# Moving one score product ahead of the row-maximum product in every second tile, and one ScalarE copy one tile later

**Profile.** How to read it: one execution, slowest core, us unless ns; L and a number is a source line. 1 busy time by engine, 2 the same in 40 slices (tenths; PEclk the granted TensorE clock), 3 DMA queues, 4 the chain that set the end, 5 groups by cost and what they waited for, 6 DMA issues and landing times.

```text
span 7462.7 us, 194810 instructions
## 1 busy us (share of the span) xinstructions
PE 7168.5 (96%) x55664; PEld 3250.6 (44%) x55664; DVE 4798.9 (64%) x9715; ACT 3937.6 (53%) x7471; POOL 1477.7 (20%) x1750
## 2 busy tenths in 40 slices
PE   2799989999999999999999999999999999899999
PEld 1544434444444444444444444444444433343333
DVE  3477767777777777777777777777777777222222
ACT  0146656666666666666666666666666666300000
POOL 0311112222222222222222222222222201110000
PEclk9889999999999999999999999999999999999999
DMA  3122223232323222232323232323232222321100
GB/s 76 57 60 65 67 59 84 73 84 71 84 74 82 74 80 78 74 84 69 85 72 84 69 84 72 84 75 84 72 84 73 77 56 70 61 43 19 33 18 5
DMA packets 531131, 506.13 MB, mean 68 GB/s; under 512 B 294804, under 2 KB 412255, under 8 KB 529786
## 3 DMA queue, kind: packets, MB, share of 16 engines
q1 hardware_dynamic: 530154, 493.82, 25.5%
HBM read 352.98 MB, written 138.28 MB: 66 GB/s over the span
## 4 chain that ended last, share of the span: by engine, by line
PE 93%; DVE 3%; issue 2%; DMA 1%; SPq 1%; ACT 1%; POOL 0%; DVEq 0%; ACTq 0%; POOLq 0%
PE score L877 20%; PE wsum L888 20%; PE two L869 18%; PE score L1048 9%; PE aux L800 7%; PE aux L838 5%; PE aux L821 4%; PE aux L768 2%; PE two L1034 1%; DVE mxs L1347 1%; PE two L1057 1%; PE aux L778 1%; PE aux L810 1%; PE wsum L1041 1%; PE two L731 0%
## 5 line engine op out<-in xcount | busy, mean ns | idle before, releaser
L1347 DVE TENSOR_REDUCE mxs<-two 128x1 f32<-128x512 f32 x6144 | 4016.1, 684 | 1603.5 <-PE two L869 1489.8
L1127 ACT ACTIVATE Pt<-score 128x512 f32<-128x512 f32 x6144 | 3520.5, 597 | 1990.0 <-PE score L877 1933.6
L877 PE MATMUL score<-Q,K 111*128 111x512 bf16 x6144 | 2358.6, 384 | 24.0 <-ACT Pt L1127 17.7
L869 PE MATMUL two<-K,Q 108*128 108x512 bf16 x6144 | 2209.1, 383 | 38.9 <-DVE mxs L1347 28.3
L888 PE MATMUL wsum<-Pt,Vh 128*32 128x256 f32 x24576 | 1649.1, 386 | 0.1
L877 PEld LDWEIGHTS score<-Q,K 111*128 111x128 bf16 x6144 | 591.6, 96 | 1528.9 <-ACT Pt L1127 1170.2
L888 PEld LDWEIGHTS wsum<-Pt,Vh 128*32 128x32 f32 x24576 | 642.0, 109 | 775.1 <-issue 367.4
L869 PEld LDWEIGHTS two<-K,Q 108*128 108x128 bf16 x6144 | 623.7, 102 | 658.2 <-DVE mxs L1347 256.1
L1534 POOL COPY Vh<-Vall 128x144 f32 (+1 forms) x384 | 117.9, 307 | 3076.4 <-PE wsum L888 3072.8
L1048 PE MATMUL score<-Vall,w2s 96*128 (+1 forms) x1536 | 674.9, 596 | 0.0
L1481 DVE TENSOR_TENSOR Pt<-score,D 128x512 f32<-128x512 f32 x256 | 177.0, 691 | 675.5 <-PE score L1048 643.1
(11 more groups left out here) (143 smaller groups left out, 3776.5 us busy)
## 6 DMA issues: line engine op xcount, KB each, us to landing
qkp<-parts SPq DMA_DIRECT2D x192, 384.0 KB, 3.5
wc<-wc_all SPq DMA_DIRECT2D x87, 486.0 KB, 4.0
Q<-qkp SPq DMA_DIRECT2D x384, 108.0 KB
K<-qkp SPq DMA_DIRECT2D x384, 108.0 KB
OPc<-o_pad SPq DMA_DIRECT2D x48, 742.5 KB
Rb<-rden_pad SPq DMA_DIRECT2D x192, 185.6 KB
o_pad<-On SPq DMA_DIRECT2D x1536, 20.6 KB
Q<-qkp SPq DMA_DIRECT2D x384, 72.0 KB
```

The costliest lines, as they stand in the source:

```text
L869: mm(p1_bank(k, par, alone), Q6[0:PROD, par, tile], K6[0:PROD, par, s * SPAN + i * BANK:s * SPAN + (i + 1) * BANK], start=True, stop=True) ...
L877: mm(score[i][:, :], K6[:, par, tile], Q6[:, par, s * SPAN + i * BANK:s * SPAN + (i + 1) * BANK], start=True, stop=True).then_inc(p2_ready, 1)
L1127: act.activation(Pt[:, kt % 4, i * BANK:(i + 1) * BANK], score[i][:, :], ACT.Exp, scale=SCALE).then_inc(exp_done, 1)
L1347: dve.tensor_reduce(mxs[:, s // 2, i, (s % 2) * 8 + q:(s % 2) * 8 + q + 1], p1_bank(2 * (8 * s + q) + i, par, alone), AX_X, ALU.max).then_ ...
```

**Old kernel.**

- median of 3 runs: 7468.15 us (7467.2 to 7474.56)
- profiled execution, its own time: 7464.74 us
- its span: 7462.7 us
- TensorE busy: 7168.5 us (96%)
- VectorE busy: 4798.9 us (64%)
- ScalarE busy: 3937.6 us (53%)
- mean granted TensorE clock: 0.986
- matmul score (e), 6144: 2358.6 us, 384 ns each
- matmul two (m), 6144: 2209.1 us, 383 ns each
- matmul wsum (pv), 24576 records: 1649.1 us, 386 ns each
- row maximum, 6144: 4016.1 us, 684 ns each
- exponential, 6144: 3520.5 us, 597 ns each

**Reference program.**

```python
attn = jax.nn.softmax(jnp.einsum('bhsnd,bhsmd->bhsnm', q, k) * SCALE, axis=-1)
o = jnp.einsum('bhsnm,bhsmd->bhsnd', attn, v)
```

**Change tried.** In tile order, with | between halves and V for pv, two tiles gave m e | m e | m e V | e m. Now they give e m | m e | m e V | e m: in the first half of every even tile the e goes ahead of the m. Apart from that, ScalarE's copy of the third part of the projection (the last keys) is put behind the exponentials of tile 21 in place of tile 20.

```diff
                         for half in range(2):
-                            behind = half == 1 and i % 2 == 1
+                            behind = half == i % 2
                             if nxt and not behind:
                                 p1(n + 1, 1 - par, s, i, half, second=first)
                             p2(n, par, s, i, half)
...
                             if q == 12:
                                 take_rstd(g, aux[1][:, :])
-                            if q in (14, 18, 20):
-                                high_part(g, (14, 18, 20).index(q))
+                            if q in (14, 18, 21):
+                                high_part(g, (14, 18, 21).index(q))
```

**Effect.** The kernel now needs 1.1% less time.

The kernel takes 7389.3 us after the change (median of 4 runs, 7378.39 to 7399.38) against 7467.67 us before: the ratio is 0.9894, with a 95% interval of 0.9877 to 0.9911. That is 78 us less, where 56 had been forecast. The profiled execution took 7399.38 us, the slowest of the four, so the spans of the two profiles lie only 65 us apart (7462.7 and 7397.4).

The account below looks back on a forecast made before the run. TensorE, busy 96% of the span, was taken to bound the unit loop; 43 us from some 86 projecting units plus 13 from the last 10 made 56 us, for 7412 us, 8 times in 10 between 7360 and 7462.

Parts of the forecast that it names:

- The main cause: Pairs with no projection slotted in: e0 one product (0.22 us) sooner, its exponential follows without the gap; about 0.11 us a pair.
- e0: Score product on TensorE, first half of an even tile; starts at 3029.68, to start one product (0.22 us) sooner.
- e3: Score product on TensorE, second half of an odd tile, right behind pv; starts at 3029.02, its exponential at 3029.45.
- e1: Score product on TensorE, second half of an even tile, behind m1 in the pair; no separate gain forecast.
- the row of four exponentials in 2.19 us: ScalarE's four exponentials: 2.33 us in the pair against 2.19 where all four scores lay ready, so 0.14 us lost.
- The m2 as the next limit: Same pairs: m2 stays at 30.41, waiting for the maximum of m3, so about 0.11 of the 0.14 us is won.
- The number of pairs: 4 to 5 gaining pairs in each of some 86 projecting units, about 12 in the last 10: 43 + 13 us.
- ScalarE's later copy of the last keys: Takes away ScalarE's 1.82 us wait for qn, but TensorE works on values meanwhile; given nothing.
- The rival path: m0 0.22 us later; VectorE's maxima slip 0.05 us in most of 16 pairs: about 7490 us; slower given 0.09.

**Why the prediction was right, and where it fell short.**

**The main cause, as forecast: ScalarE gets the score e0 one product sooner, and e2 no longer waits for it.** The numbers 0 and 1 stand for the halves of an even tile, 2 and 3 for those of the odd tile behind it. Between two pv (the products with the values) the kernel before ran e3, m3, m0, e0, m1, e1, m2, e2. The e2 may start only when the exponential of e0 has freed its bank, and ScalarE was done with the exponential of e3 before e0 had delivered. With e0 ahead of m0 the exponentials follow each other without the gap, and a pair of tiles into which nothing else is slotted takes 2.934 us from pv to pv in place of 3.053. The prediction put 0.11 us on this; 0.119 was measured. Two runs show the cause. With the new order alone, the copy left in its old place, the pair took 2.935 us. With the old order and exponentials of half the width (the rest of the weights left at zero) it fell to 2.933 as well, although e0 kept its late place. One reading of the prediction was wrong without harm: it took the row of four exponentials in 2.19 us for one in which all four scores lay ready. In the trace before only two did; e0 and e1 started at 3015.62 and 3016.06, while ScalarE was already at work, each just in time for its turn. After the change the four took 2.21 us.

**The m2 as the next limit: right.** It was said to keep its place, since it waits for the maximum of m3; it loads 2.39 us behind the pv in both kernels. That is why the gain is 0.119 us and no more. With e0 put ahead of m3 as well, m2 loaded at 2.61 us and the pair took 3.15, so moving m3 back by one product costs 0.22 us.

**The number of pairs: too low, and this makes up most of the missing 22 us.** The prediction gave the gain to 4 to 5 pairs in each of 86 projecting units and held that elsewhere the projection covers the wait. The 4 to 5 were right, but the pair behind tile 25 (from its pv to that of tile 27) was missed. There the products of the values stand between m3 and the next tile, so ScalarE has no exponential in hand when e0 comes, and the whole 0.22 us by which e0 moves goes through to e2: 3.794 us fell to 3.584. Here are e0, its exponential and the load for e2 in the same unit, before (pv at 3021.17) and after (pv at 3002.62):

```profile
3023.58 0.38 PE L877 MATMUL score<-Q,K 111*128 111x512 bf16 x1
...
3023.99 0.60 ACT L1127 ACTIVATE Pt<-score 128x512 f32<-128x512 f32 x1 [0.80 <-PE score L877]
...
3024.64 0.10 PEld L877 LDWEIGHTS score<-Q,K 111*128 111x128 bf16 x1 [0.53 <-ACT Pt L1127]
```

```profile
3004.80 0.38 PE L877 MATMUL score<-Q,K 111*128 111x512 bf16 x1
...
3005.22 0.60 ACT L1128 ACTIVATE Pt<-score 128x512 f32<-128x512 f32 x1 [0.58 <-PE score L877]
...
3005.87 0.10 PEld L877 LDWEIGHTS score<-Q,K 111*128 111x128 bf16 x1 [0.31 <-ACT Pt L1128]
```

That is 0.21 x 86 = 18 us. In the last ten units, which project nothing, more pairs gained than forecast: in units 87 to 93, counted from 0, it was 14 or 15 of 16, and each became 1.82 to 2.00 us shorter, 1.9 on average, not 12 x 0.11 = 1.3. The very last unit has no m beside its e, and there most pairs stayed within 0.002 us.

The sum by measured terms: 0.119 x 4.5 x 86 = 46 us, plus 18 us, plus about 1.9 x 9 = 17 us in the last units that have an m, plus 0.013 x 86 = 1 us from the pairs behind tiles 19 and 21 together (-0.055 and +0.042), less 0.12 x 38 = 5 us that the pair behind tile 1 loses on average in the even units that fold. That makes 77 us, and 78 were measured; the forecast was 56. The terms come from one profiled execution of each kernel, so that they meet the difference of the medians within 1 us is partly luck. Why the stretch with the fold became longer stays open: before and after, its median was 5.866 and 6.045 us, with the order alone 6.019, and with the copy alone 5.764.

**ScalarE's later copy of the last keys, to which the prediction gave nothing: this step failed.** With the copy alone moved the kernel took 7478.67 us against 7468.81, so alone it gains nothing, as the prediction said. Its reason does not hold as it stood, though: while ScalarE waited for qn (the scaled keys from VectorE), from 3012.81 to 3014.63, TensorE made pv, e3 and m3, and the values started only at 3014.57, behind the same qn. And the order alone, with the copy left behind tile 20, took 7404.35 us, 15 us more than the order and the later copy together. The new order makes a new wait: e0 of tile 22 needs the exponential of e2 of tile 21, which ScalarE runs only after the copy, which waits 1.87 us for qn; and with e0 ahead of m0 and m1, these two wait as well and VectorE after them. The pair from the pv of tile 21 to that of tile 23 took 4.666 us with the order alone and 4.489 with both, 0.177 us in each of 86 units, which is 15.2 us. Together with the pair before it, it takes 7.55 to 7.56 us in odd units of all other kernels, also with exponentials of half the width, and 7.725 with the order alone. The prediction priced the two parts of the change one by one and missed what the first does to the second. The Trainium skill, page "PSUM — Partial Sum Buffer", section "Engine vs sequencer instructions", says that matmuls start and complete in program order. The trace with the order alone agrees: m0 started 0.23 us behind the waiting e0, at 3000.64, although the maximum of the third m before it had been taken by 2998.74.

**The rival path, VectorE losing because m0 comes later: not seen** at the 0.05 us in most of 16 pairs that it would have needed. The pairs under the projection of queries and keys stayed within 0.005 us (4.571 and 4.568 behind tile 9). Where nothing else is slotted in, VectorE has the maximum of m3 in hand while m0 is late: the row of three maxima starts 1.65 us behind the pv and takes 1.89 us, before and after. Where VectorE did stand idle for m0, behind tile 21 (0.34 us), the pair became 0.042 us longer, but the one ahead of it 0.055 shorter.

**What to carry to other kernels.**

When two products alternate for two consumers on an engine that seems full, follow the chain of each bank (product, consumer, next product into that bank) and move the product whose consumer would run dry; a place that costs nothing on one side gave 0.12 us here in some pairs and 0.21 in another. An instruction that is moved ahead takes its wait with it: whatever stands behind it now waits too, so look on the other engine for anything that can hold its releaser back (here a copy that waited 1.87 us for its input) and move that out of the way in the same change. Price the parts of a change together as well as singly: 64 us for the order (7404.35 against 7468.81), none for the copy, 78 for both (7389.3 against 7467.67).

**What was not expected of the hardware.**

In the profile after the change, a stretch of the seventh unit ran at the lower level of TensorE's granted clock, which the profile of before does not show in that unit. The view of stretches, with busy time and count of each engine, then granted clock, DMA share and GB/s:

```profile
790.00:796.00 6.00, 3.69 (x36) 1.45 (x32) 3.32 (x8) 2.66 (x5) 0.00 (x0) 0.92 0.15 41
796.00:813.00 17.00, 17.00 (x85) 7.74 (x76) 7.61 (x18) 6.48 (x12) 0.30 (x1) 0.52 0.26 66
813.00:830.00 17.00, 17.00 (x130) 7.42 (x130) 12.91 (x31) 11.44 (x21) 0.31 (x1) 1.00 0.11 34
```

TensorE had been busy 3.69 of the 6 us before; then, over 17 us, the granted clock was 0.52 (nearly all of it at 1.2 GHz), and 85 matmuls went through where the next 17 us took 130 at 2.4 GHz. From the pv of its tile 1 to that of the next unit the unit took 7.2 us longer than in the profile of before. One such stretch is a tenth of a per cent of this kernel, whose four runs lie 21 us apart.
